# A rewritten schedule for an RWKV-and-mixture-of-experts kernel: groups of two batches, units of two 256-column weight tiles, heads in pairs

## The edit

All of the kernel's program is written anew, without hardware loops. A group is now a pair of batches (256 tokens), of which there are eight, and a unit is two weight tiles on one group: 24 gate and up matmuls of 256 columns and 12 down matmuls of 256 columns, again 96 units. The gate and up halves have separate PSUM buffers, two each, and separate semaphores. The first pair's head alone stands ahead of the first unit; the second pair's is begun there, and each of the others is cut into pieces that are placed in fixed slots, counted in units before its group's first unit (OFF). From the sixth unit on, VectorE multiplies the up half by the routing factors in PSUM, and that by silu's result. Both normalisations move from VectorE to ScalarE (as scale and bias), the exponents' differences become ScalarE relus with a bias, the products with ctx move from GpSimd to VectorE, and six of the 24 weight tiles have their low half made on VectorE. The weights in DRAM and the matmuls' total columns are the same.

```diff
-BG = 4
-GTOK = BG * T
+NP = B // 2
+PT = 2 * T
+W = KH * PT
...
+UPC = 3
+CPG = 4
+UPG = UPC * CPG
+NU = NP * UPG
...
+RING = 5
+HR = 6
+SR = 3
+EARLY = 5
+
+OFF = dict(stats1=-20, norm1=-19, kT=-17, pp=-17, D=-16, relus=-15, exps=-14, kvev=-13,
+           aa=-12, adds=-11, recip0=-10, recip1=-9, x2=-8, nat=-7, stats2=-6, norm2=-5,
+           xnT=-4, xh=-4, xl=-4, lg=-3, pre=-3, exp_r=-2, post=-2, cT=-1, comb=0)
+
+ON_DVE = (13, 15, 17, 19, 21, 23)
+TILES_EARLY = 10
+TILES_AT = {0: [10], 1: [11], 2: [12, 13], 3: [14, 15], 4: [16, 17], 5: [18, 19], 6: [20, 21], 7: [22, 23]}
...
+        def head_relus(act, p):
+            act.wait_ge(D_ready, p + 1)
...
+            for kh in range(KH):
+                src = halves(D[:])[:, kh, :]
+                for i, (sign, col) in enumerate(((1.0, 0), (1.0, 4), (-1.0, 6), (-1.0, 2))):
+                    last = nc.scalar.activation(halves(E[:, i, :])[:, kh, :], src, ACT.Relu, scale=sign,
+                                                bias=bias[:, col + kh:col + kh + 1])
+            last.then_inc(relu_done, 1)
+
+        def head_exps(act, p):
+            act.wait_ge(relu_done, p + 1)
+            nc.scalar.activation(E[:, 0:4, :], E[:, 0:4, :], ACT.Exp, scale=-1.0).then_inc(E_ready, 1)
+
+        def head_norm2(act, p):
...
+            for i in range(2):
+                last = nc.scalar.activation(xn2[:, i, :], ps_nat[:, i, :], ACT.Identity, scale=rs2[:, i, :],
+                                            bias=nmr2[:, i, :])
+            last.then_inc(xn2_ready, 1)
...
+        def unit_h(dve, n):
+            u = ps_u[:, n % 2, :]
+            h = hidden[:, n % HR, :]
+            dve.wait_ge(u_done, n + 1)
+            wait_comb(dve, n)
+            nc.vector.tensor_tensor(u, u, comb_slice(n), ALU.mult).then_inc(cu_ready, 1)
+            dve.wait_ge(silu_ready, n + 1)
+            dve.wait_ge(cu_ready, n - EARLY + 1)
+            nc.vector.tensor_tensor(h, h, u, ALU.mult).then_inc(h_ready, 1)
...
+            for n in range(EARLY):
+                if n == EARLY - 1:
+                    unit_prod(dve, n)
+                unit_weigh(dve, n)
+            for n in range(NU):
+                if n >= EARLY:
+                    unit_h(dve, n)
+                for j in TILES_AT.get(n, []):
+                    if j in ON_DVE:
+                        weight_low_dve(dve, j)
+                p = due(n, "aa")
+                if p is not None:
+                    head_aa(dve, ch, p)
...
+        def gate_up(pe, n):
+            g, s = unit_of(n)
+            if s == 0:
+                pe.wait_ge(xl_ready, g + 1)
+            if g == 0:
+                for j in (2 * s, 2 * s + 1):
+                    wait_tile(pe, j)
+            for gu, bank, done in ((0, ps_g, g_done), (1, ps_u, u_done)):
+                if n >= 2 and gu == 0:
+                    pe.wait_ge(silu_ready, n - 1)
+                if n >= 2 and gu == 1:
+                    if n - 2 < EARLY:
+                        pe.wait_ge(prod_ready, n - 1)
+                    else:
+                        pe.wait_ge(h_ready, n - 1)
+                for k in range(2):
+                    j = 2 * s + k
+                    for kh in range(KH):
+                        at = j * WT_COLS + (kh * 2 + gu) * P
+                        tok = slice(kh * PT, (kh + 1) * PT)
+                        for i, (w, xx) in enumerate(((w_hi, x_hi), (w_hi, x_lo), (w_lo, x_hi))):
+                            last = nc.tensor.matmul(bank[:, n % 2, k * PT:(k + 1) * PT], w[:, at:at + P],
+                                                    xx[:, g % XR, tok], start=(kh == 0 and i == 0),
+                                                    stop=(kh == KH - 1 and i == 2))
+                last.then_inc(done, 1)
...
+            head_kT(pe, 0)
+            head_kT(pe, 1)
+            head_nat(pe, 0)
+            head_xnT(pe, 0)
+            route_lg(pe, 0)
+            for n in range(NU):
+                gate_up(pe, n)
+                if n == 2:
+                    route_cT(pe, 0)
...
+                for d in downs_after(n):
+                    down(pe, d)
```

More of the change, by code:

```diff
@@ L32, with unit_of, due, begun_early @@
 GU_UNSCALE = 1.0 / (WSCALE * XSCALE)
[L35 to L45, removed]
+UPC = 3
+CPG = 4
+UPG = UPC * CPG
+NU = NP * UPG
+NCH = NU // UPC
+CHUNKS = [(g, q) for g in range(NP) for q in range(CPG)]
+FIRST = [UPC * CHUNKS.index((g, 0)) for g in range(NP)]
+LAST = [UPC * CHUNKS.index((g, CPG - 1)) + UPC - 1 for g in range(NP)]
+BASE = FIRST
+RING = 5
+HR = 6
+SR = 3
+XR = 3
+CR = 3
+EARLY = 5
[5 more added lines that the diff above has]
+TILES_AT = {0: [10], 1: [11], 2: [12, 13], 3: [14, 15], 4: [16, 17], 5: [18, 19], 6: [20, 21], 7: [22, 23]}
+def unit_of(n):
+    g, q = CHUNKS[n // UPC]
+    s = UPC * q + n % UPC
+    return g, s
+def due(n, piece):
+    for p in range(NP):
+        if BASE[p] + OFF[piece] == n and p > 0:
+            return p
+    return None
+def begun_early(p, piece):
+    return BASE[p] + OFF[piece] < 0
+def downs_after(n):
+    if n < 4:
+        return []
+    if n < 7:
+        return {4: [0], 5: [1, 2], 6: [3, 4]}[n]
+    return [n - 2]
 class Chain:
-    def __init__(self, eng, sem, base):
-        self.eng, self.sem, self.base, self.n = eng, sem, base, 0
+    def __init__(self, eng, sem):
+        self.eng, self.sem, self.n = eng, sem, 0
     def link(self, ins):
@@ L160, in take_own @@
[L160 to L182, removed]
+        ident = sb("ident", [P, P])
@@ L187, in rwkv_moe_kernel @@
-        xt0_loaded = sem("xt0_loaded")
-        xrest_loaded = sem("xrest_loaded")
+        x_loaded = [sem(f"x_loaded{i}") for i in range(2)]
+        xt_loaded = [sem(f"xt_loaded{i}") for i in range(2)]
+        xrest_loaded, xtrest_loaded = sem("xrest_loaded"), sem("xtrest_loaded")
         w_loaded = [sem(f"w_loaded{i}") for i in range(RING)]
[L190 to L193, removed]
@@ new lines, in rwkv_moe_kernel, with on_dve_before, wait_tile @@
+        h_ready, hh_ready, hl_ready = sem("h_ready"), sem("hh_ready"), sem("hl_ready")
+        down_done, evac_ready, out_done = sem("down_done"), sem("evac_ready"), sem("out_done")
+        block = st.enter_context(nc.Block())
+        def on_dve_before(j):
+            return sum(1 for t in ON_DVE if t <= j)
+        def wait_tile(eng, j):
+            if j in ON_DVE:
+                eng.wait_ge(wl_dve, on_dve_before(j))
+            else:
+                eng.wait_ge(wl_pool, j + 1 - on_dve_before(j))
@@ new lines, in load_comb @@
+        def load_comb(sp, c):
+            g, q = CHUNKS[c]
+            if c >= CR:
+                sp.wait_ge(h_ready, UPC * (c - CR) + UPC)
+            dst = comb_of[:, c % CR, :].rearrange("p (m r t) -> p m r t", m=2, r=3)
+            rows = comb_dram[8 * q:8 * q + 8, g * PT:(g + 1) * PT].rearrange("(m e) t -> e m t", m=2)
+            for r in range(3):
+                first = INTER - (P - INTER) * r
+                for e, lo, hi in ((r, 0, first), (r + 1, first, P)):
+                    sp.dma_start(dst[lo:hi, :, r, :],
+                                 rows[e:e + 1].broadcast_to([hi - lo, 2, PT])).then_inc(comb_loaded[c % CR], 16)
@@ new lines, in _ @@
+            sp.dma_start(x_nat[:, 0:2, :], x_of(0, 1)).then_inc(x_loaded[0], 16)
+            load_weights(sp, 0)
+            sp.dma_start(ctxT[:, 0, :], ctx[0]).then_inc(xt_loaded[0], 16)
+            sp.dma_start(xT[:, 0, :], xt[0]).then_inc(xt_loaded[0], 16)
+            load_weights(sp, 1)
+            sp.dma_start(x_nat[:, 2:4, :], x_of(1, 2)).then_inc(x_loaded[1], 16)
+            for j in range(2, 4):
+                load_weights(sp, j)
+            sp.dma_start(ctxT[:, 1, :], ctx[1]).then_inc(xt_loaded[1], 16)
@@ new lines, in _ @@
+            for c in range(CR):
+                load_comb(sp, c)
+            loaded = TILES_EARLY + 2
+            for n in range(NU):
+                for j in TILES_AT.get(n, []):
+                    if j + 2 < NJ and j + 2 >= loaded:
+                        load_weights(sp, j + 2)
+                c = (n + 2 * UPC) // UPC
+                if n % UPC == 0 and CR <= c < NCH:
+                    g, q = CHUNKS[c]
+                    if q == 0:
+                        write_comb(sp, g)
+                    load_comb(sp, c)
+                for g in range(NP):
+                    if LAST[g] + 4 == n:
+                        store_group(sp, g)
@@ new lines, in _ @@
+            weight_high(act, 1)
+            head_relus(act, 0)
+            head_exps(act, 0)
+            head_norm1(act, 1)
+            for j in range(2, 7):
+                weight_high(act, j)
+            head_norm2(act, 0)
+            head_xh(act, 0)
+            head_relus(act, 1)
+            route_exp(act, 0)
+            head_exps(act, 1)
+            unit_silu(act, 0)
+            weight_high(act, 7)
+            unit_silu(act, 1)
+            weight_high(act, 8)
+            unit_silu(act, 2)
@@ new lines, in _ @@
+            weight_high(act, 9)
```

(203 more changed lines are left out.)

1036 lines of the change are left out of this document (292 added, 744 removed).

## The program it belongs to

```python
x = x + tanh(g_xattn[0]) * wkv(time_decay, time_first, layernorm(x), ctx)   # x, ctx: 16 batches x 128 tokens x 256 channels
x = x + tanh(g_ffn[0]) * moe(layernorm(x))

# wkv, for every batch and channel, a recurrence over the 128 tokens (k = layernorm(x), v = ctx, w = -exp(decay)):
ww = u + k_t;  q = max(pp, ww);  e1 = exp(pp - q);  e2 = exp(ww - q)
y_t = (e1*aa + e2*v_t) / (e1*bb + e2)
ww2 = pp + w;  q2 = max(ww2, k_t);  e1b = exp(ww2 - q2);  e2b = exp(k_t - q2)
aa, bb, pp = e1b*aa + e2b*v_t, e1b*bb + e2b, q2

# moe, 32 experts of 96 inner channels, all of them computed for every token:
probs = softmax(x @ gate.T); keep the top 8, normalise, drop those under TAU (0.05), normalise: comb[token, expert]
for e in experts:
    g, u = split(x @ gate_up[e].T);  out += (silu(g) * u) @ down[e].T * comb[:, e]
```

## The kernel as it stood

| engine or group | busy us (share of the span) | instructions |
|---|---|---|
| TensorE matmul (PE) | 417.0 (80%) | 1936 |
| TensorE weight load (PEld) | 184.1 (35%) | 1936 |
| VectorE (DVE) | 401.6 (77%) | 833 |
| ScalarE (ACT) | 234.6 (45%) | 413 |
| GpSimd (POOL) | 233.2 (45%) | 229 |
| DVE, product by the up half (L797) | 65.5, 683 ns each | 96 |
| DVE, product by the routing factors (L803) | 69.1, 720 ns each | 96 |
| the chain that ended last | DVE 50%, PE 24%, issue 14%, ACT 7% | |

### Profiler output for the unedited kernel

How to read it: one execution, slowest core, us unless ns; L and a number is a source line. 1 busy time by engine, 2 the same in 40 slices (tenths; PEclk the granted TensorE clock), 3 DMA queues, 4 the chain that set the end, 5 groups by cost and what they waited for, 6 DMA issues and landing times.

```text
span 520.4 us, 7376 instructions
## 1 busy us (share of the span) xinstructions
PE 417.0 (80%) x1936; PEld 184.1 (35%) x1936; DVE 401.6 (77%) x833; ACT 234.6 (45%) x413; POOL 233.2 (45%) x229
## 2 busy tenths in 40 slices
PE   1003596686896888979798989989898999999995
PEld 1002232232342333434343433434343444444442
DVE  6998988978889888898989899888888653333333
ACT  4732538446475453527253543635362533333331
POOL 2666456664666544435244443353443432232231
PEclk9999887998898899999999999999999999999999
DMA  8913253161520202211120203121212133121111
GB/s 290 348 31 91 60 158 113 30 177 47 154 92 34 69 21 82 81 63 61 47 78 26 87 20 127 26 85 39 77 47 64 59 88 116 62 71 71 60 61 40
DMA packets 25183, 43.67 MB, mean 84 GB/s; under 512 B 4256, under 2 KB 6688, under 8 KB 25152
## 3 DMA queue, kind: packets, MB, share of 16 engines
q1 hardware_dynamic: 24864, 43.27, 26.0%
q10 hardware_dynamic: 288, 0.04, 0.0%
HBM read 40.93 MB, written 2.36 MB: 83 GB/s over the span
## 4 chain that ended last, share of the span: by engine, by line
DVE 50%; PE 24%; issue 14%; ACT 7%; DMA 3%; POOL 1%; DVEq 1%; SPq 0%; POOLq 0%; ACTq 0%
PE ps_gu L966 15%; PE ps_acc L975 7%; DVE hidden L797 6%; DVE hidden L803 5%; DVE work L717 4%; ACT L414 2%; DVE work L711 2%; DVE work L712 2%; DVE work L679 2%; DVE work L697 2%; DMA comb_of<-comb_dram 2%; ACT hidden L425 1%; DVE work L723 1%; DVE work L705 1%; DVE eq_s L776 1%
## 5 line engine op out<-in xcount | busy, mean ns | idle before, releaser
L574 POOL TENSOR_TENSOR h_lo<-hidden,h_hi 128x512 f16<-128x512 f32 x96 | 114.5, 1193 | 159.5 <-ACT h_hi L431 159.5
L966 PE MATMUL ps_gu<-xn_hi,w_hi 128*128 128x512 f16 x384 | 149.3, 389 | 4.2 <-DVE hidden L797 3.8
L966 PE MATMUL ps_gu<-xn_lo,w_hi 128*128 128x512 f16 x384 | 148.7, 387 | 0.0
L966 PE MATMUL ps_gu<-xn_hi,w_lo 128*128 128x512 f16 x384 | 148.4, 386 | 0.0
L431 ACT CAST h_hi<-hidden 128x512 f16<-128x512 f32 x96 | 59.1, 616 | 197.2 <-DVE hidden L803 197.2
L797 DVE TENSOR_TENSOR hidden<-hidden,ps_gu 128x512 f32<-128x512 f32 x96 | 65.5, 683 | 74.5 <-ACT hidden L425 74.4
L975 PE MATMUL ps_acc<-h_hi,w_hi 128*128 128x512 f16 x192 | 74.5, 388 | 17.0 <-POOL h_lo L574 16.5
L803 DVE TENSOR_TENSOR hidden<-hidden,comb_of 128x512 f32<-128x512 f32 x96 | 69.1, 720 | 9.0 <-DMA comb_of<-comb_dram 4.0
L975 PE MATMUL ps_acc<-h_hi,w_lo 128*128 128x512 f16 x192 | 74.3, 387 | 0.0
L975 PE MATMUL ps_acc<-h_lo,w_hi 128*128 128x512 f16 x192 | 74.3, 387 | 0.0
L425 ACT ACTIVATE hidden<-ps_gu 128x512 f32<-128x512 f32 x96 | 56.8, 592 | 34.2 <-PE ps_gu L966 34.1
(11 more groups left out here) (191 smaller groups left out, 513.6 us busy)
## 6 DMA issues: line engine op xcount, KB each, us to landing
comb_of<-comb_dram SPq DMA_DIRECT2D x64, 192.0 KB, 2.8
w_stage<-in_weights SPq DMA_DIRECT2D x24, 384.0 KB, 4.0
comb_of<-comb_dram SPq DMA_DIRECT2D x64, 128.0 KB, 3.0
comb_of<-comb_dram SPq DMA_DIRECT2D x64, 64.0 KB, 2.5
ctxT<-in_ctx SPq DMA_DIRECT2D x4, 512.0 KB, 10.2
xT<-in_xt SPq DMA_DIRECT2D x4, 512.0 KB, 9.8
out_y<-xT SPq DMA_DIRECT2D x8, 256.0 KB, 3.1
x_nat<-in_x SPq DMA_DIRECT2D x1, 1536.0 KB, 10.9
```

The lines of the kernel that those rows point to most:

```text
L574: nc.gpsimd.tensor_tensor(h_lo[:, s % 3, :], hidden[:, s % 3, :], h_hi[:, s % 3, :], ALU.subtract).then_inc(hl_ready, 1)
L966: last = nc.tensor.matmul(ps_gu[:, s % 2, gu, :], w[:, col], xx[:, kh, tok], start=(kh == 0 and i == 0), stop=(kh == KH - 1 and i == 2))
```

## Measured

The kernel now needs 7.0% more time.

The changed kernel takes 558.14 us (four runs, 557.36 to 559.34) against 521.94 us beside it: 1.0696 times as long, with a 95% interval of 1.068 to 1.0711. The forecast was 470 us.

A forecast was written before the change was run, and what follows sets the result against it. It took a late first unit, waits for VectorE with a lowered clock, and TensorE's pace after 400 us as bounds. The sum was 522 - 12 (earlier start) - 38 (waits regained) = 472, with shorter ends 470 us, range 446 to 500.

The forecast's parts named there:

- VectorE's work a group (41 us) lies under TensorE's (49 us): Per group after the change: some 41 us of VectorE and 49 of TensorE, so TensorE leads.
- the 56 us that the kernel before lost to waits for VectorE and to a lowered clock: From 52 to 400 us: matmuls took 38 and 18 us longer than at 213 ns each; clock 0.91.
- 38 come back: While heads run among units: about 38 of the 56 us regained as VectorE falls from 401.6 to 330 us.
- The rest that the forecast allowed for stalls and clock, 18 us: The part of the 56 us not regained: stalls while weights are split and a lowered clock early on.
- The rival that the forecast named: All 3456 256-column matmuls: some 20 ns each over half a 512-column one, adding 69 us, about 539; slower had chance 0.06.
- the 213 ns that the forecast worked with: After 400 us, TensorE alone setting the pace: 539 matmuls in 115.04 busy us, 213 ns each.
- 38 to 42 were forecast: Start of TensorE's first unit: halved head ahead of it, start at 38 to 42 us, 12 us sooner.
- 330 were forecast: VectorE's busy time: 330 us in place of 401.6, by work moved to ScalarE and routing operations serving two batches.

## Looking back

### Why the prediction was wrong

**The main cause.** The kernel became slower because the routing factors, which go to DRAM and come back spread over partitions, are read back slowly: their rows lie 8 KB apart, each read now takes 1 KB of a row instead of 2, and a reload lands after 10.8 us in the median instead of 2.8. With the rows 9 KB apart and nothing else changed, the same reload (six transfers at a time, where the kernel before asked two) lands after 3.1 us and the kernel takes 501.8 us instead of 558.14; with the rows side by side, at the same packets, 500.53. VectorE's wait for the factors falls from 103.7 to 52.6 us (from 85.3 to 45.3 at the group boundaries, from 18.4 to 7.3 in the first group), and the last weight tile of the first group is split at 93.5 instead of 112.4 us, since weights share the queue with the reloads. Of the 56 us, 19 are that first group: the second group's first unit starts at 111.6 us instead of 130.6. The other 37 come later, some 5 in each group: a group took 59.5 to 62.7 us from its first unit to the next group's, and with the rows 9 KB apart 54.3 to 55.4.

**The second cause.** The reload lies on the path at all because a group's factors are finished only about one unit ahead of their first use. With the heads of five groups (the work on a pair of batches ahead of its routing) moved together with the routing five units earlier, and the slow reload kept, the kernel took 516.43 us, 41.7 less. With a fast reload (rows side by side, 2 KB at a read) the same move gave 13.2 us (484.87 from 498.08). So the two losses are not a sum: a late reload costs as long as it takes.

**The step that failed.** The forecast added up engines: VectorE's work a group (41 us) lies under TensorE's (49 us), so TensorE leads, and of the 56 us that the kernel before lost to waits for VectorE and to a lowered clock, 38 come back. It had no term for the reload of the factors, on which VectorE had lost only 4.0 us before and now waits 103.7. A group took some 60 us instead of 49. The change altered how rows are read (half as long, with two experts' rows 32 KB apart in a transfer), how many transfers are asked at once (six a chunk of three units instead of two a unit), how much time there is between the factors and their use, and what frees the up half's buffers for TensorE: before it was the product by the up half, which needs no factors, and now it is the product by the factors. Each could be read from the whole diff; that the reload had only been hidden before could be read from its landing time (2.8 us). The rest that the forecast allowed for stalls and clock, 18 us, was far too little: the granted clock, 0.973 before, was 0.911 over the span, and 0.59 from 60 to 100 us, after TensorE had gone idle.

**The rival that the forecast named** for a slower kernel, 256-column matmuls at 20 ns above half of a 512-column one, is not what happened. In the kernel before, 512-column matmuls at full clock start 216 ns apart (the 213 ns that the forecast worked with is a mean that includes shorter ones). Two down units of the changed kernel, 24 matmuls of 256 columns, took 2.62 us at full clock, 109 ns each, which is about 1 ns over half, some 4 us over all 3456:

```profile
105.63 2.62 PE ps_acc L802 x24
```

That row is of the chain of waits of the changed kernel (start us, length us, what). The Trainium skill, "TensorE: Matmul & The Clock Gate", section "Back-to-back issue gap", lists 262 cycles for 256 columns as the gap of an isolated matmul at full clock, which at 2.4 GHz is an estimate of 109 ns; the trace agrees with its 109.

**What was right.** The first unit starts at 37.6 us (38 to 42 were forecast, 52.4 before). VectorE is busy 336.5 us (330 were forecast). Where the factors are early, TensorE leads as forecast: with the heads moved it is busy 99.35 of the 100 us from 300 on, with the slow reload, and with the fast one 198.29 of the 200 us from 200 on; a group then takes 49.7 us, where 49 were forecast. With fast reload and earlier heads the kernel took 484.87 us, inside the range of 446 to 500. What it still loses lies ahead of 230 us: its first three groups took 75.2, 62.4 and 54.2 us, 42.7 over three at 49.7, where the forecast left 18 for stalls and clock. From 60 to 100 us TensorE was busy 24.93 us at a granted clock of 0.83; the causes there were not taken apart.

**What stays open.** Why rows 8 KB apart are slow to read: no run looks inside the DRAM. The kernel before also had its rows 8 KB apart, read 2 KB of each and landed in 2.8 us. The rates point to the longer read and not to the fewer transfers at once: a reload moved 169 to 184 GB/s before, and in the changed kernel some 89 from its first slices on, when only two transfers were on the way, as before, and 71 on the mean of a stretch with each transfer cut in two; but no run changed the length of the read alone at 8 KB. It was not tried either whether the old order of VectorE's two products, which frees TensorE's buffers without the factors, would have hidden the late reload. The Trainium skill, "DMA: Bandwidth & Descriptors", section "Latency and other measured facts", tells of row pitches at large powers of two that slow copies and of a cure by padding; its pitches begin at 512 KiB and its streams are of another kind. These runs agree with the cure (1 KB of padding gave 56 us) and show it at 8 KB, far below.

### What to carry to other kernels

When a change halves a tile, look at every DRAM tensor that is cut by it, at the length of a read and the pitch between rows, and not only at the engines' work; a transfer that now lands three times later on the same bytes, here at a steady rate of some 80 GB/s, may do so for its addresses rather than its packets or the bandwidth, and one more column block as padding tests it in one line. (The share of the DMA engines' time is no sure sign: it was 34% in one stretch at 79 GB/s, and 69% in one at 71 GB/s, with the transfers cut in two.) A round trip that is hidden has a price of its own; before its producer is moved nearer to its use, read its landing time and count the distance in units. Where a run changes size, layout and shape together, as the one that took 498.08 us did, its success does not say which: the packet size looked certain, and at the same packets the layout alone gave 500.53 us.

### What the runs showed of the hardware

- A pitch of 8 KB between 1 KB rows, each read many times by broadcast, kept a reload at 79 GB/s with 34% of the DMA engines' time; at 9 KB, or with the rows 1 KB apart, the same packets landed in 3.1 us instead of 10.8 and took 27.8 and 27.5% of the engines' time over the span instead of 43.6%.
- At the same pitch of 8 KB, reads of 2 KB in the kernel before ran at 169 to 184 GB/s, about twice as fast.
- Two runs in a transfer, or one, made no difference (557.1 and 558.14 us).
- 256-column matmuls with a weight load each kept 109 ns at full clock, beside 216 ns for 512 columns: twice the loads cost about 1 ns a matmul.
